# Routing of two expert layers: the two largest by sorted maximum and one replacement, and layer 3's biases added last

## The chip, the cores and the metric

The kernel runs on the eight cores of one Trainium2 chip. Each core works on its own two of sixteen batch elements; for the two mixture-of-experts layers below, no core sends anything to another. The metric is the device time in microseconds of the slowest core, as the median of several runs.

The engines have short names in the rows: PE is TensorE (matrix products), PEld its weight loads, DVE is VectorE, ACT is ScalarE, POOL is GpSimd, and SP is the engine that only issues DMAs (SPq is its queue). Each engine runs its own instructions in order; the engines meet by semaphores that are waited for and counted up.

## The reference, cut to what matters

The model has four layers, each with a cross attention and a feed-forward part. The change is in the feed-forward parts of layers 1 and 3. Both pick two of eight experts for each token (row of `x`):

```python
def _L1_ffn_ref(x, router_w, expert_bias, w1, w3, w2, sw1, sw3, sw2):
    ...
    logits = xf @ router_w.T + expert_bias
    rw, sel = jax.lax.top_k(logits, TOPK)
    rw = jax.nn.softmax(rw.astype(jnp.float32), axis=-1).astype(x.dtype)
    onehot = jax.nn.one_hot(sel, E, dtype=x.dtype)
    combine = jnp.einsum('tk,tke->te', rw, onehot)
    ...   # sum over experts of combine * FFN_e(x), plus two shared experts
def _L3_ffn_ref(x, W_experts, b_experts, W_router, b_router):
    ...
    router_logits = jnp.einsum('bsd,ed->bse', x, W_router) + b_router
    router_weights = jax.nn.softmax(router_logits, axis=-1)
    ...   # top_k(2): the weights of all but the two largest are set to zero
    expert_out = jnp.einsum('bsd,eod->bseo', x, W_experts) + b_experts
    return jnp.einsum('bseo,bse->bso', expert_out, router_weights)
```

The result of each is multiplied by a gate and added to `x`. The part of layer 3 is the last computation of the whole model.

## The kernel before

A core has 2 x 56 = 112 tokens, so `TP` is 112 and the number of token tiles, `TILES`, is 1: every loop over tiles runs once, and all routing tensors are 112 partitions by 8 experts of fp32. The stages of the model stand one after the other in the program, each in blocks that end in a barrier of all engines. The order within a block is written out by hand for each engine. `do` (class `Steps`) wraps a DVE operation so that the next one waits for its end.

`first_largest` finds the largest of eight by five DVE operations: maximum, compare with it, multiply by a ranking constant (`first_first`, 8 down to 1, so that the first of equals wins), maximum again, compare again. It gives a one-hot row.

**Layer 1** (`layer1_ffn`). PE computes the router's logits (L2140) and then the up products of the ten experts (two shared, eight routed, L2124). On DVE stand first one half of a guard on a large bias tensor for the next attention (`guard_bias`, L1298 and L1299, on `side_rows`, which DMAs fill from `in_fside`), then `routing()`: bias, `first_largest`, a masked copy, `first_largest` again, the difference of the two maxima. ACT takes its exponential (L2157), loads the table for Silu and starts on the experts (L2164). DVE then builds the shares (L2200 to L2208), and after that goes through the experts: a multiply `hidden(e)` (L2174) that waits for Silu, and from e = 4 on an `add(e - 4)` (L2182) of a scaled product to `x_tok`. From e = 2 on, a half of the guard stands in front of `hidden(e)`: tile 2 for e = 2 and 3, tile 3 for e = 4 and 5, tile 4 for e = 6 and 7, and half of tile 5 for e = 8. SP issues the loads of tiles 3 to 5 at the start of this block, behind the last experts' weights (L1263); they wait for nothing from DVE.

**Layer 3** (`layer3_ffn`). PE computes the router's logits (L2446), then with `experts(0)` the products of `x` with all eight experts, two products of 512 columns (L2457, counted by `out_done` after the second). Then it waits for the routing's result `share`, turns it (L2465), waits until ACT has moved it (L2482) and multiplies it with the eight bias rows (L2471). On DVE stand the softmax, `first_largest` twice, three operations that make `share`, then the addition of the biases' product to `x` (L2509), then for each of eight experts one operation `x += product * share` (L2519), each of which waits for the one before it. After them comes the barrier, and SP stores `x` (L340).

The names `share`, `best`, `route` and `total` are small tiles in SBUF; `ps` is PSUM, eight banks.

Of the kernel before, what the change touches and what calls it, by code (L numbers as in the profile page):

```python
# [21 lines left out]
ALU = mybir.AluOpType  # L22
ACT = mybir.ActivationFunctionType
# [89 lines left out]
def constants():  # L113

    p = np.arange(128)
    c = {}
    c["ident"] = np.eye(128)
    c["group_mask"] = ((p[:, None] % 32) // HD == np.arange(4)[None]).astype(np.float64)
    r = np.arange(TP)

    ph = np.zeros((128, 2, 2, 128))
    for f in range(2):
        for t in range(HT):
            for h2 in range(2):
                ph[f * HT + t, f, h2] = p // HD == 2 * t + h2
    c["pick_head"] = ph.reshape(128, -1)
    c["first_first"] = np.broadcast_to(8.0 - np.arange(8), (128, 8))
    pair = np.zeros((128, 2))
    pair[:TP] = r[:, None] // S == np.arange(2)[None]
    c["pair_mask"] = pair  # L130
    c["eps"] = np.full((128, 1), EPS)

    c["row_head"] = p[:, None] // (len(PRODUCTS) * HD) == np.arange(2)[None]
    c["fold"] = p[:, None] % 32 == np.arange(32)[None]
    return c
# [312 lines left out]
def own_banks(ps, first=0):  # L448

    return banks(ps, first, TILES)  # L450
# [1606 lines left out]
    project_and_add(k, w["Wo"], layer, w["bo"] if biased else None)  # L2057


def first_largest(v, do, k, values, largest, key, onehot):  # L2060

    wide = lambda z: z.unsqueeze(2).to_broadcast([TP, TILES, 8])
    do(v.tensor_reduce(largest, values, X, ALU.max))  # L2063
    do(v.tensor_tensor(key, values, wide(largest), ALU.is_equal))  # L2064
    do(v.tensor_tensor(key, key, k.c["first_first"][0:TP].unsqueeze(1).to_broadcast([TP, TILES, 8]), ALU.mult))  # L2065
    do(v.tensor_reduce(k.stat[:, 0, :], key, X, ALU.max))  # L2066
    do(v.tensor_tensor(onehot, key, wide(k.stat[:, 0, :]), ALU.is_equal))  # L2067


def load_experts(sp, k):  # L2070
# [6 lines left out]
def layer1_ffn(k, scope, upcoming):  # L2077
# [12 lines left out]
    best = k.sb("best1", [TP, 3, TILES], scope=scope)  # L2090
# [18 lines left out]
    with nc.Block() as block:  # L2109
# [44 lines left out]
        @block.scalar  # L2154
        def _(act):
            act.wait_ge(diff_ready, 1)
            act.activation(best[:, 2, :], best[:, 2, :], ACT.Exp).then_inc(ratio_ready, 1)  # L2157
            warm(act, k, ACT.Silu)
            for e in range(EXPERTS1):
                act.wait_ge(up_done, e + 1)  # L2160
                if e >= UP_BANKS:

                    act.wait_ge(down_done, e - UP_BANKS + 1)
                act.activation(hid[:, e % UP_BANKS], up_bank(e)[:, 0], ACT.Silu).then_inc(silu_done, 1)  # L2164
            warm(act, k, ACT.Sqrt)

        @block.vector
        def _(v):
            do = Steps(v, steps)

            def hidden(e):

                v.wait_ge(silu_done, e + 1)
                v.tensor_tensor(hid[:, e % UP_BANKS], hid[:, e % UP_BANKS], up_bank(e)[:, 1],  # L2174
                                ALU.mult).then_inc(hid_done, 1)

            def add(e):

                v.wait_ge(down_done, e + 1)
                if e > 0:  # L2180
                    v.wait_ge(added, e)
                v.scalar_tensor_tensor(out=k.x[:, 0, :], in0=y_of(e), scalar=share[:, e, 0:1], in1=k.x[:, 0, :],  # L2182
                                       op0=ALU.mult, op1=ALU.add).then_inc(added, 1)

            def routing():

                logits, key, one, two, rest = (route[:, i] for i in range(5))
                flat = lambda z: z.rearrange("p t e -> p (t e)")
                by_expert = lambda z: z.rearrange("p t e -> p e t")
                wide = lambda z: z.unsqueeze(1).to_broadcast([TP, E1, TILES])  # L2190
                v.wait_ge(logits_done, 1)
                do(v.tensor_tensor(logits, ps[0:TP, ROUTE_BANK, 0:E1].rearrange("p (t e) -> p t e", e=E1),
                                   w["bias"][0:TP].unsqueeze(1).to_broadcast([TP, TILES, E1]), ALU.add))
                first_largest(v, do, k, logits, best[:, 0, :], key, one)
                do(v.scalar_tensor_tensor(out=flat(rest), in0=flat(one), scalar=-FMAX / 2, in1=flat(logits),
                                          op0=ALU.mult, op1=ALU.add))
                first_largest(v, do, k, rest, best[:, 1, :], key, two)
                v.tensor_tensor(best[:, 2, :], best[:, 1, :], best[:, 0, :], ALU.subtract).then_inc(diff_ready, 1)
                v.wait_ge(ratio_ready, 1)
                do(v.tensor_scalar(best[:, 0, :], best[:, 2, :], 1.0, None, ALU.add))  # L2200
                do(v.reciprocal(best[:, 0, :], best[:, 0, :]))
                do(v.tensor_scalar(best[:, 0, :], best[:, 0, :], k.gate[:, 5:6], None, ALU.mult))
                do(v.tensor_tensor(best[:, 1, :], best[:, 2, :], best[:, 0, :], ALU.mult))
                do(v.tensor_tensor(by_expert(one), by_expert(one), wide(best[:, 0, :]), ALU.mult))
                do(v.tensor_tensor(by_expert(two), by_expert(two), wide(best[:, 1, :]), ALU.mult))
                do(v.tensor_tensor(share[:, NSH:, :], by_expert(one), by_expert(two), ALU.add))
                do(v.memset(share[:, 0:NSH, :], 1.0))
                do(v.tensor_scalar(share[:, 0:NSH, :], share[:, 0:NSH, :], k.gate[:, 5:6], None, ALU.mult))  # L2208

            upcoming.guard_bias(v, 1, 1)  # L2210
            routing()
            LAG = 4
            guarded = [(t, i) for t in range(2, GUARDS_POOL[0] + 1) for i in range(len(upcoming.halves(t, False)))]
            for e in range(EXPERTS1):
                if EXPERTS_EARLY <= e < EXPERTS_EARLY + len(guarded):
                    upcoming.guard_bias(v, *guarded[e - EXPERTS_EARLY])
                hidden(e)
                if e >= LAG:
                    add(e - LAG)
            for e in range(EXPERTS1 - LAG, EXPERTS1):  # L2220
                add(e)
# [207 lines left out]
def layer3_ffn(k, scope, C):  # L2429
# [10 lines left out]
    logits, key, one, two, share = (route[:, i] for i in range(5))  # L2440
    with nc.Block() as block:
        @block.tensor
        def _(pe):
# [5 lines left out]

            def experts(t):  # L2450

                if t >= 4:
                    pe.wait_ge(taken, 2 * E3 * (t // 2 - 1))
                elif t == 3:
                    pe.wait_ge(bias_added, 1)
# [5 lines left out]
            for t in range(min(2, TILES)):  # L2461
                experts(t)
            pe.wait_ge(shared, 1)
            for t in range(TILES):
# [9 lines left out]
            for t in range(2, TILES):  # L2474
                experts(t)

        @block.scalar
        def _(act):
# [7 lines left out]
        def _(v):  # L2486
# [12 lines left out]
            first_largest(v, do, k, logits, best[:, 0, :], key, one)  # L2499

            do(v.scalar_tensor_tensor(out=flat(share), in0=flat(one), scalar=-2.0, in1=flat(logits),  # L2501
                                      op0=ALU.mult, op1=ALU.add))
            first_largest(v, do, k, share, best[:, 0, :], key, two)
            do(v.tensor_tensor(one, one, two, ALU.add))  # L2504
            do(v.tensor_tensor(logits, logits, one, ALU.mult))
            v.tensor_scalar(share, logits, k.gate[:, 7:8], None, ALU.mult).then_inc(shared, 1)  # L2506
            v.wait_ge(bias_done, 1)
            v.wait_ge(shared, 1)
            v.tensor_tensor(k.x, k.x, own_banks(ps, 6),  # L2509
                            ALU.add).then_inc(bias_added, 1)  # L2510
            v.wait_ge(bias_added, 1)

            for t in range(TILES):
                v.wait_ge(out_done, t + 1)
                for e in range(E3):
                    if e > 0:

                        v.wait_ge(taken, t * E3 + e)
                    v.scalar_tensor_tensor(out=k.x[:, t, :],  # L2519
                                           in0=ps[0:TP, 2 * (t % 4) + e // 4, e % 4 * D:e % 4 * D + D],  # L2520
                                           scalar=share[:, t, e:e + 1], in1=k.x[:, t, :],
                                           op0=ALU.mult, op1=ALU.add).then_inc(taken, 1)


def layer3_context(k):
# [595 lines left out]
```

## Time and profile before

| | us |
|---|---|
| median of three runs (range) | 541.54 (541.11 to 542.65) |
| the profiled execution, its own time | 541.61 |
| its span, slowest core (core 7) | 539.8 |
| spans of the eight cores | 537.2 to 539.8 |
| DVE busy | 398.6 (74%) |
| PE busy | 427.2 (79%) |

The span runs from the first to the last instruction of a core; the execution's own time is 1.8 us longer, by what lies before and after. All times in the rows count from the start of the core's span. A row "idle before" tells how long the engine stood still ahead of an instruction, and which instruction or DMA of whom ended that.

### The profile page before, as it was taken

To read this page: it belongs to the slowest core of one execution; us is meant where nothing else is said; L and a number is where in the kernel's file an instruction comes from. 1 tells how busy PE (TensorE), PEld (TensorE's weight loads), DVE (VectorE), ACT (ScalarE), POOL (GpSimd) and SP (SyncE) were. 2 spreads that over 40 slices of the span, in tenths; PEclk is the share of its full clock that TensorE was granted. 3 is DMA by queue.
4 is the path that set the end of the run, shared out by engine and by line. 5 is a ranking of instruction groups with operands and counts; after the bars stand their busy time and mean duration, and the time that the engine had idled before them with its cause. 6 is when DMAs were issued, how large, how long until landed. Compare 5 with 4: busy or idle time off the path is not lost. (4 is left out here: it accounts for less than half of the span.)

```text
span 539.8 us, 10372 instructions; the slowest of 8 cores (537.2 to 539.8 us)
## 1 busy us (share of the span) xinstructions
PE 427.2 (79%) x3929; PEld 276.4 (51%) x3929; DVE 398.6 (74%) x905; ACT 280.2 (52%) x492; POOL 192.1 (36%) x213
## 2 busy tenths in 40 slices
PE   7999999998777877975374899986568778888823
PEld 3556765753234745754373587862455335454311
DVE  2665577987757697995595968746548999999954
ACT  3536245444426877853123589655437675646610
POOL 5228123620002523600031001006407899768800
PEclk9888888888776888996875699995569999999966
DMA  8702710183000152504998009500525460600000
GB/s 222 188 1 55 150 54 2 42 197 102 1 1 1 47 137 47 151 2 132 253 209 182 5 1 171 164 1 0 142 74 137 94 172 1 168 7 2 1 0 5
DMA packets 14397, 44.83 MB, mean 83 GB/s; under 512 B 2554, under 2 KB 2794, under 8 KB 14236
## 3 DMA queue, kind: packets, MB, share of 16 engines
q1 hardware_dynamic: 14348, 44.18, 33.9%
q8 instruction: 31, 0.51, 0.4%
q14 instruction: 18, 0.15, 0.1%
HBM read 25.10 MB, written 0.06 MB: 47 GB/s over the span
## 5 line engine op out<-in xcount | busy, mean ns | idle before, releaser
L2875 ACT ACTIVATE probs<-ps 125x896 f32<-125x896 f32 x48 | 43.9, 914 | 31.9 <-PE ps L2830 31.7
L2950 POOL TENSOR_TENSOR folded<-probs 125x448 f32<-125x448 f32 x48 | 54.4, 1134 | 7.4 <-ACT probs L2875 6.2
L2897 DVE TENSOR_REDUCE top<-ps 125x16 f32<-125x896 f32 x48 | 51.9, 1081 | 3.4 <-PE ps L2814 3.3
L2830 PE MATMUL ps<-own_head,minus_top_T 128*128 128x448 bf16 x96 | 26.4, 357 | 7.5 <-ACT minus_top_T L2867 7.5
L411 ACT ACT_TABLE_LOAD x18 | 23.1, 1283 | 14.5 <-PEq L1687 11.1
L1922 DVE CUSTOM_DVE_ANT_0 parts_region<-ps,side_rows,l2a_row_floor 112x1000 f32<-112x1000 f32 x16 | 20.1, 1258 | 13.8 <-PE ps L1728 13.6
L1846 ACT ACTIVATE l1a_probs_T<-ps 125x448 f32<-125x448 f32 x48 | 23.1, 547 | 13.5 <-PE ps L1743 13.5
L2909 DVE TENSOR_REDUCE sums<-folded 125x16 f32<-125x448 f32 x48 | 29.1, 607 | 0.3 <-POOL folded L2950 0.3
L2814 PEld LDWEIGHTS ps<-q_blocks,k_rows 128*128 128x128 bf16 x384 | 23.5, 98 | 10.5 <-issue 2.0
L2844 PE MATMUL ps<-probs,v_scaled 125*32 125x224 f32 x384 | 27.7, 362 | 1.2 <-POOL v_scaled L2960 1.2
L1452 POOL TENSOR_SCALAR tok_tmp<-scratch 128x500 f32<-128x500 f32 x6 | 3.6, 603 | 67.9 <-ACT scratch L1346 67.9
L2814 PE MATMUL ps<-q_blocks,k_rows 128*128 128x112 bf16 x384 | 26.7, 213 | 1.3 <-PEq L2734 1.3
L1831 ACT ACTIVATE parts_region<-parts_region,xn_T 112x1500 f32<-112x1500 f32 x16 | 24.9, 1556 | 5.5 <-DVE xn_T L1928 5.3
L1846 ACT ACTIVATE l2a_probs_T<-ps 125x448 f32<-125x448 f32 x48 | 23.1, 552 | 5.9 <-PE ps L1743 5.8
L1743 PEld LDWEIGHTS ps<-const_pack,parts_region 112*125 112x125 f32 x192 | 24.4, 197 | 2.4 <-issue 0.9
L1743 PE MATMUL ps<-const_pack,parts_region 112*125 112x112 f32 x192 | 24.6, 280 | 0.0
L602 PE MATMUL ps<-side_rows 128*32 128x320 f32 x256 | 21.8, 487 | 1.8 <-DMA side_rows<-in_ctx 1.2
L2658 POOL TENSOR_TENSOR side_rows<-side_rows,k_parts 128x500 f32<-128x500 f32 x12 | 13.7, 1138 | 26.0 <-ACT k_parts L2651 25.9
L1726 PE MATMUL ps<-k_rows,l2a_q_blocks 96*112 96x500 bf16 x48 | 20.6, 429 | 2.9 <-DVE xn_T L1922 1.5
L2040 POOL TENSOR_SCALAR l2a_mask_T<-l2a_mask_T 125x672 f32<-125x672 int32 x2 | 3.8, 1893 | 50.2 <-DMA l2a_mask_T<-in_mask_T 45.6
L2960 POOL TENSOR_TENSOR v_scaled<-v,rinv 125x128 f32<-125x128 f32 x48 | 19.4, 407 | 5.2 <-DVE rinv L2915 2.8
L662 PEld LDWEIGHTS ps<-kv_rows,q_rows 8*64 8x64 f32 x512 | 18.3, 150 | 5.6 <-issue 5.6
(416 smaller groups left out, 1151.1 us busy)
## 6 DMA issues: line engine op xcount, KB each, us to landing
k_rows<-parts_region SPq DMA_DIRECT2D x48, 187.5 KB, 11.4
k_rows<-k_parts SPq DMA_DIRECT2D x48, 187.5 KB, 3.9
side_rows<-in_fside SPq DMA_DIRECT2D x5, 656.2 KB, 19.5
experts<-in_experts SPq DMA_DIRECT2D x8, 384.0 KB, 7.5
parts_region<-in_ctxT SPq DMA_DIRECT2D x4, 750.0 KB, 6.3
side_rows<-in_fside SPq DMA_DIRECT2D x1, 1968.8 KB, 11.2
k_rows<-in_pack_l1a SPq DMA_DIRECT2D x2, 752.0 KB, 14.8
side_rows<-in_ctxT SPq DMA_DIRECT2D x2, 750.0 KB, 7.7
```

Source lines behind the costliest of these rows:

```text
L411: act.activation(k.warmed[:, k.warms:k.warms + 1], k.c["eps"] if src is None else src, func)
L602: ins = pe.matmul(ps[STRIP_ROWS * j:STRIP_ROWS * (j + 1), slot(n) + c, 0:cols], wt[:, at:at + STRIP_ROWS], src[:, j * cols:(j + 1) * cols] ...
L1743: ins = pe.transpose(ps[0:CH, T_BANK + g, j * TP:(j + 1) * TP], lg_at(t)[:, c * CH:(c + 1) * CH], k.ident[0:TP, 0:TP])
L1831: act.activation(lg_at(t), lg_at(t), ACT.Exp, bias=neg[:, u, t:t + 1], accum_out=sums[:, u, t:t + 1]).then_inc(p_ready, 1)
L1846: act.activation(pT[:, t // 2 % 2, g * GT:(g + n) * GT, t % 2 * TP:(t % 2 + 1) * TP].rearrange("p (g j) n -> p g j n", g=n), ps[0:CH, T_BA ...
L2814: ins = pe.matmul(pair_of(m)[:, a, at * TP:(at + 1) * TP], C.kx[:, n % SETS3, t, c * CH:c * CH + 128], qx[:, b, t, :], start=(at == 0), st ...
L2830: ins = pe.matmul(heads(pair_of(m)[:, a, :]), minus_T[:, m % SLOTS_S].rearrange("p a n -> p (a n)"), own_head[:, a * HEADS // 2:(a + 1) * ...
L2844: ins = pe.matmul(ps[32 * g:32 * g + 32, O_BANK, 0:GQ], vs[:, m % RING, 32 * g:32 * g + 32], pr[:, m % RING, g * GQ:(g + 1) * GQ], start=( ...
L2875: act.activation(pr[:, m % RING, :].rearrange("p (a n) -> p a n", a=2), pair_of(m)[0:CH], ACT.Exp).then_inc(exped, 1)
L2897: v.tensor_reduce(top[:, m % FOLD_RING, :].rearrange("p (a h) -> p a h", a=2), pair_of(m)[0:CH].rearrange("p a (h q) -> p a h q", q=S), X, ...
L2909: v.tensor_reduce(sums[:, m % RING, :], folded[:, m % FOLD_RING, :].rearrange("p (h q) -> p h q", h=HEADS), X, ALU.add).then_inc(sum_done, 1)
L2950: pool.tensor_tensor(folded[:, m % FOLD_RING, :].rearrange("p (h q) -> p h q", h=HEADS), z[:, :, 0:S // 2], z[:, :, S // 2:S], ALU.add).th ...
```

## The change

`first_largest` and its constant are gone. In their place stands `top_two`: the DVE's sorted maximum of eight values (`max`), a memset that overwrites places 3 to 8 of it by the most negative number, `match_replace`, which puts that number in place of the two remaining values where they are found, and one compare with the original, which gives 1 for both chosen experts at once.

```diff
-def first_largest(v, do, k, values, largest, key, onehot):
-
-    wide = lambda z: z.unsqueeze(2).to_broadcast([TP, TILES, 8])
-    do(v.tensor_reduce(largest, values, X, ALU.max))
-    do(v.tensor_tensor(key, values, wide(largest), ALU.is_equal))
-    do(v.tensor_tensor(key, key, k.c["first_first"][0:TP].unsqueeze(1).to_broadcast([TP, TILES, 8]), ALU.mult))
-    do(v.tensor_reduce(k.stat[:, 0, :], key, X, ALU.max))
-    do(v.tensor_tensor(onehot, key, wide(k.stat[:, 0, :]), ALU.is_equal))
+def top_two(v, do, values, ranked, rest, chosen):
+
+    do(v.max(ranked, values))
+    do(v.memset(ranked[:, 2:], -FMAX))
+    do(v.match_replace(rest, ranked, values, -FMAX))
+    do(v.tensor_tensor(chosen, rest, values, ALU.not_equal))
...
 def layer1_ffn(k, scope, upcoming):
...
         def _(act):
             act.wait_ge(diff_ready, 1)
-            act.activation(best[:, 2, :], best[:, 2, :], ACT.Exp).then_inc(ratio_ready, 1)
+            act.activation(route[:, 1, 0, :], route[:, 1, 0, :], ACT.Exp).then_inc(ratio_ready, 1)
...
             def routing():
...
+                logits, power, ranked, rest, chosen = (route[:, i, 0, :] for i in range(5))
+                do(v.memset(share[:, 0:NSH, 0], 1.0))
+                do(v.tensor_scalar(share[:, 0:NSH, 0], share[:, 0:NSH, 0], k.gate[:, 5:6], None, ALU.mult))
                 v.wait_ge(logits_done, 1)
...
+                do(v.tensor_tensor(logits, ps[0:TP, ROUTE_BANK, 0:E1], w["bias"][0:TP], ALU.add))
+                do(v.tensor_reduce(total[:, 0:1], logits, X, ALU.max))
+                v.tensor_scalar(power, logits, total[:, 0:1], None, ALU.subtract).then_inc(diff_ready, 1)
+                top_two(v, do, logits, ranked, rest, chosen)
                 v.wait_ge(ratio_ready, 1)
...
+                do(v.tensor_tensor(power, power, chosen, ALU.mult))
+                do(v.tensor_reduce(total[:, 0:1], power, X, ALU.add))
+                do(v.reciprocal(total[:, 1:2], total[:, 0:1]))
+                do(v.tensor_scalar(share[:, NSH:, 0], power, total[:, 1:2], k.gate[:, 5:6], ALU.mult, ALU.mult))
...
 def layer3_ffn(k, scope, C):
...
-            first_largest(v, do, k, logits, best[:, 0, :], key, one)
-
-            do(v.scalar_tensor_tensor(out=flat(share), in0=flat(one), scalar=-2.0, in1=flat(logits),
-                                      op0=ALU.mult, op1=ALU.add))
-            first_largest(v, do, k, share, best[:, 0, :], key, two)
-            do(v.tensor_tensor(one, one, two, ALU.add))
-            do(v.tensor_tensor(logits, logits, one, ALU.mult))
-            v.tensor_scalar(share, logits, k.gate[:, 7:8], None, ALU.mult).then_inc(shared, 1)
-            v.wait_ge(bias_done, 1)
+            for t in range(TILES):
+                top_two(v, do, logits[:, t, :], ranked[:, t, :], rest[:, t, :], chosen[:, t, :])
+            v.scalar_tensor_tensor(out=flat(share), in0=flat(logits), scalar=k.gate[:, 7:8], in1=flat(chosen),
+                                   op0=ALU.mult, op1=ALU.mult).then_inc(shared, 1)
             v.wait_ge(shared, 1)
-            v.tensor_tensor(k.x, k.x, own_banks(ps, 6),
-                            ALU.add).then_inc(bias_added, 1)
-            v.wait_ge(bias_added, 1)
...
+            v.wait_ge(taken, TILES * E3)
+            v.wait_ge(bias_done, 1)
+            v.tensor_tensor(k.x, k.x, own_banks(ps, 6), ALU.add).then_inc(bias_added, 1)
```

On DVE, at the end of the program (layer 3's routing, from the last operation of the softmax on), these rows stood before; `route` is logits, key, one-hot rows and share.

```order
L2498 TENSOR_TENSOR route<-route,best 112x8
L2063 TENSOR_REDUCE best<-route 112x1
L2064 TENSOR_TENSOR route<-route,best 112x8
L2065 TENSOR_TENSOR route<-route,const_pack 112x8
L2066 TENSOR_REDUCE ln_stat<-route 112x1
L2067 TENSOR_TENSOR route<-route,ln_stat 112x8
L2501 SCALAR_TENSOR_TENSOR route<-route 112x8
...
L2505 TENSOR_TENSOR route<-route 112x8
L2506 TENSOR_SCALAR route<-route,gate 112x8
L2509 TENSOR_TENSOR x_tok<-x_tok,ps 112x128
L2519 SCALAR_TENSOR_TENSOR x_tok<-ps,route,x_tok 112x128 x8
```

The rows left out there are the second `first_largest` and the sum of the two one-hot rows (L2504). In the changed kernel the same place on DVE reads:

```order
L2480 TENSOR_TENSOR route<-route,best 112x8
L2061 MAX route<-route 112x8
L2062 MEMSET route 112x6
L2063 MATCH_REPLACE route<-route 112x8
L2064 TENSOR_TENSOR route<-route 112x8
L2483 SCALAR_TENSOR_TENSOR route<-route,gate 112x8
L2493 SCALAR_TENSOR_TENSOR x_tok<-ps,route,x_tok 112x128 x8
L2499 TENSOR_TENSOR x_tok<-x_tok,ps 112x128
```

Fourteen operations between the softmax and `share` have become five, and the addition of the biases' product has moved from ahead of the eight expert additions to behind them.

On DVE in layer 1's routing, between the first half guard and the first `hidden`, these rows stood before (`first_largest` once more in the place left out):

```order
L2192 TENSOR_TENSOR route<-ps,l1f_pack 112x8
L2063 TENSOR_REDUCE best<-route 112x1
...
L2198 TENSOR_TENSOR best<-best 112x1
L2200 TENSOR_SCALAR best<-best 112x1
L2201 RECIPROCAL best<-best 112x1
L2202 TENSOR_SCALAR best<-best,gate 112x1
L2203 TENSOR_TENSOR best<-best 112x1
L2204 TENSOR_TENSOR route<-route,best 112x8
L2206 TENSOR_TENSOR share<-route 112x8
L2207 MEMSET share 112x2
L2208 TENSOR_SCALAR share<-share,gate 112x2
```

In the changed kernel they are these, `power` being the logits less their maximum, whose exponential ACT now takes for all eight experts:

```order
L2185 MEMSET share 112x2
L2186 TENSOR_SCALAR share<-share,gate 112x2
L2188 TENSOR_TENSOR route<-ps,l1f_pack 112x8
L2189 TENSOR_REDUCE total<-route 112x1
L2190 TENSOR_SCALAR route<-route,total 112x8
L2061 MAX route<-route 112x8
L2062 MEMSET route 112x6
L2063 MATCH_REPLACE route<-route 112x8
L2193 TENSOR_TENSOR route<-route 112x8
L2194 TENSOR_REDUCE total<-route 112x1
L2195 RECIPROCAL total<-total 112x1
L2196 TENSOR_SCALAR share<-route,total,gate 112x8
```

The operation that ACT waits for (L2190, before L2198) now stands fifth and not thirteenth, and the shared experts' two operations have moved from the end to the front. PE, POOL, ACT and SP issue the same operations in the same order as before in both stages. The constants' pack is 8 columns narrower (681 for 689), so every tile allocated behind it starts 32 bytes earlier in each partition.

## Rows read from the trace of the kernel before

**Rows 1.** The page: span, and each engine's busy time, share and instructions
```profile
span 539.8 us, 10372 instructions; the slowest of 8 cores (537.2 to 539.8 us)
...
PE 427.2 (79%) x3929; PEld 276.4 (51%) x3929; DVE 398.6 (74%) x905; ACT 280.2 (52%) x492; POOL 192.1 (36%) x213
```

**Rows 2.** Timeline of layer 3's end, core 7: start us, us, engine, line
```profile
527.65 3.73 PE L2457 MATMUL ps<-side_rows,xn_T 128*112 128x512 f32 x4
...
529.26 0.16 DVE L2063 TENSOR_REDUCE best<-route 112x1 f32<-112x8 f32 x1
529.46 0.17 DVE L2064 TENSOR_TENSOR route<-route,best 112x8 f32<-112x8 f32 x1
...
531.85 0.23 DVE L2506 TENSOR_SCALAR route<-route,gate 112x8 f32<-112x8 f32 x1
532.14 0.08 PEld L2465 LDWEIGHTS ps<-const_pack,route 112*8 112x8 f32 x1 [2.36 <-DVE route L2506]
...
532.74 0.47 PE L2471 MATMUL ps<-side_rows,share_T 8*112 8x128 f32 x2 [0.34 <-ACT share_T L2482]
533.25 0.29 DVE L2509 TENSOR_TENSOR x_tok<-x_tok,ps 112x128 f32<-112x128 f32 x1 [1.16 <-PE ps L2471]
533.72 3.06 DVE L2519 SCALAR_TENSOR_TENSOR x_tok<-ps,route,x_tok 112x128 f32<-112x128 f32 x8 [0.18 <-DVE x_tok L2509]
537.50 0.37 SPq L340 DMA_DIRECT2D out<-x_tok  x1
```

**Rows 3.** Timeline of TensorE alone, the last of the four pieces of L2457
```profile
530.32 1.06 PE L2457 MATMUL ps<-side_rows,xn_T 128*112 128x512 f32 x1
```

**Rows 4.** The chain that ended last: its last piece
```profile
536.42 0.35 DVE x_tok L2519
```

**Rows 5.** Timeline of VectorE in layer 2's routing, 64 wide
```profile
374.71 0.23 DVE L2370 MAX8 slot_best<-slot_logits 112x8 f32<-112x64 f32 x1
374.98 0.09 DVE L2371 MATCH_VALUE_LOAD slot_rest<-slot_best,slot_logits 112x8 f32 x1
...
375.30 0.22 DVE L2372 TENSOR_TENSOR slot_rest<-slot_rest,slot_logits 112x64 f32<-112x64 f32 x1
```

**Rows 6.** Timeline of layer 1's routing, core 7
```profile
252.41 0.17 DVE L2192 TENSOR_TENSOR route<-ps,l1f_pack 112x8 f32<-112x8 f32 x1
...
254.99 0.20 ACT L2157 ACTIVATE best<-best 112x1 f32<-112x1 f32 x1 [4.44 <-DVE best L2198]
...
256.62 0.83 ACT L2164 ACTIVATE hidden<-ps 128x224 f32<-128x224 f32 x3
256.69 0.06 DVE L2207 MEMSET share<- 112x2 f32 x1
256.79 0.23 DVE L2208 TENSOR_SCALAR share<-share,gate 112x2 f32<-112x2 f32 x1
257.06 0.68 DVE L2174 TENSOR_TENSOR hidden<-hidden,ps 128x224 f32<-128x224 f32 x2
```

**Rows 7.** Timeline of layer 1, core 7: SP's loads and VectorE's stop
```profile
252.67 2.21 SPq L1263 DMA_DIRECT2D side_rows<-in_fside  x3
...
267.53 0.55 DVE L1298 TENSOR_SCALAR tok_tmp<-side_rows 112x750 f32<-112x750 f32 x1 [6.06 <-DMA side_rows<-in_fside]
```

**Rows 8.** The same stop on core 1, the shortest of the eight
```profile
265.10 0.55 DVE L1298 TENSOR_SCALAR tok_tmp<-side_rows 112x750 f32<-112x750 f32 x1 [4.42 <-DMA side_rows<-in_fside]
```

**Rows 9.** Timeline, core 7: last products of layer 1
```profile
280.65 1.67 PE L2134 MATMUL ps<-experts,hidden 128*112 128x128 f32 x12 [2.03 <-DVE x_tok L2182]
```

**Rows 10.** Timeline, core 6: the same products
```profile
278.68 2.87 PE L2134 MATMUL ps<-experts,hidden 128*112 128x128 f32 x12 [2.03 <-DVE x_tok L2182]
```

**Rows 11.** Windows, core 7: end of layers 1 and 3; granted clock third from the right
```profile
280.00:282.00 2.00, 1.35 (x11) 1.31 (x12) 1.76 (x6) 0.52 (x2) 0.00 (x0) 1.00 1.05 195
...
528.00:532.00 4.00, 3.38 (x4) 0.69 (x3) 3.11 (x19) 0.21 (x1) 0.00 (x0) 0.53 0.00 0
```

**Rows 12.** Windows, core 6: end of layer 1
```profile
280.00:282.00 2.00, 1.55 (x8) 1.23 (x6) 0.93 (x3) 0.00 (x0) 0.00 (x0) 0.51 1.03 228
```

More of the change, by code:

```diff
@@ L126, in constants @@
     c["pick_head"] = ph.reshape(128, -1)
-    c["first_first"] = np.broadcast_to(8.0 - np.arange(8), (128, 8))
     pair = np.zeros((128, 2))
@@ L2089, in layer1_ffn @@
     route = k.sb("route1", [TP, 5, TILES, 8], scope=scope)
-    best = k.sb("best1", [TP, 3, TILES], scope=scope)
+    total = k.sb("total1", [TP, 2], scope=scope)
     share = k.sb("share1", [TP, EXPERTS1, TILES], scope=scope)
@@ L2185, in routing @@
             def routing():
[L2187 to L2190, printed above, removed]
+                logits, power, ranked, rest, chosen = (route[:, i, 0, :] for i in range(5))
+                do(v.memset(share[:, 0:NSH, 0], 1.0))
+                do(v.tensor_scalar(share[:, 0:NSH, 0], share[:, 0:NSH, 0], k.gate[:, 5:6], None, ALU.mult))
@@ L2191, in routing @@
                 v.wait_ge(logits_done, 1)
-                do(v.tensor_tensor(logits, ps[0:TP, ROUTE_BANK, 0:E1].rearrange("p (t e) -> p t e", e=E1),
-                                   w["bias"][0:TP].unsqueeze(1).to_broadcast([TP, TILES, E1]), ALU.add))
-                first_largest(v, do, k, logits, best[:, 0, :], key, one)
-                do(v.scalar_tensor_tensor(out=flat(rest), in0=flat(one), scalar=-FMAX / 2, in1=flat(logits),
-                                          op0=ALU.mult, op1=ALU.add))
@@ L2197, in routing @@
-                first_largest(v, do, k, rest, best[:, 1, :], key, two)
-                v.tensor_tensor(best[:, 2, :], best[:, 1, :], best[:, 0, :], ALU.subtract).then_inc(diff_ready, 1)
-                v.wait_ge(ratio_ready, 1)
[L2200 to L2208, printed above, removed]
+                do(v.tensor_tensor(logits, ps[0:TP, ROUTE_BANK, 0:E1], w["bias"][0:TP], ALU.add))
@@ L2439, in layer3_ffn @@
     layer_norm(k)
-    logits, key, one, two, share = (route[:, i] for i in range(5))
+    logits, ranked, rest, chosen, share = (route[:, i] for i in range(5))
     with nc.Block() as block:
@@ L2450, in experts @@
             def experts(t):
[L2452 to L2455, printed above, removed]
                 for a in range(2):
@@ L2459, in experts @@
                 ins.then_inc(out_done, 1)
-            for t in range(min(2, TILES)):
+            for t in range(TILES):
                 experts(t)
@@ L2473, in _ @@
             ins.then_inc(bias_done, 1)
-            for t in range(2, TILES):
-                experts(t)
         @block.scalar
@@ L2498, in _ @@
             do(v.tensor_tensor(logits, logits, wide(best[:, 1, :]), ALU.mult))
-            first_largest(v, do, k, logits, best[:, 0, :], key, one)
-            do(v.scalar_tensor_tensor(out=flat(share), in0=flat(one), scalar=-2.0, in1=flat(logits),
-                                      op0=ALU.mult, op1=ALU.add))
-            first_largest(v, do, k, share, best[:, 0, :], key, two)
-            do(v.tensor_tensor(one, one, two, ALU.add))
-            do(v.tensor_tensor(logits, logits, one, ALU.mult))
-            v.tensor_scalar(share, logits, k.gate[:, 7:8], None, ALU.mult).then_inc(shared, 1)
-            v.wait_ge(bias_done, 1)
+            for t in range(TILES):
+                top_two(v, do, logits[:, t, :], ranked[:, t, :], rest[:, t, :], chosen[:, t, :])
+            v.scalar_tensor_tensor(out=flat(share), in0=flat(logits), scalar=k.gate[:, 7:8], in1=flat(chosen),
+                                   op0=ALU.mult, op1=ALU.mult).then_inc(shared, 1)
             v.wait_ge(shared, 1)
-            v.tensor_tensor(k.x, k.x, own_banks(ps, 6),
-                            ALU.add).then_inc(bias_added, 1)
-            v.wait_ge(bias_added, 1)
             for t in range(TILES):
@@ L2515, in _ @@
                 for e in range(E3):
-                    if e > 0:
+                    if t * E3 + e > 0:
                         v.wait_ge(taken, t * E3 + e)
```

## The prediction

> **What bounds the kernel now.** I read the page first: DVE is busy for 398.6 of 539.8 us [rows 1], so no engine is the bound everywhere, and a saving on DVE counts only where DVE is what the end waits for. Then I read the chain that ended last. In layer 3 it is DVE all the way, up to the last expert addition, which begins at 536.42 and takes 0.35, so ends at 536.77 [rows 4]; the store is issued 0.73 us later [rows 2]. In the timeline of that stage the reader is to see three things. The fourteen small operations from 529.26 to 531.85 + 0.23 follow each other at 0.20 us (529.26, 529.46). Behind them DVE stands still for 1.16 us, because the shares go to PE, to ACT and back to PE before the biases can be added at 533.25. And PE's expert products, which began at 527.65, are done at 530.32 + 1.06 = 531.38, long before DVE wants them at 533.72 [rows 2, 3].
>
> For layer 1 I looked at what ends DVE's waits. Between the routing and the end of the stage there is one long one: at 267.53 DVE has stood still for 6.06 us until the load of `in_fside` landed [rows 7]. It is there on all eight cores, and the shortest is 4.42 us [rows 8].
>
> **The change in layer 1.** The chain before goes from the logits at 252.41 to the first `hidden` at 257.06, 4.65 us [rows 6]. In the new order the memset and the scaling of the shared experts come first: 0.10 and 0.27 us (256.69 to 256.79 to 257.06) [rows 6]. Then come the logits and the maximum at 0.20 each [rows 2], and the subtraction, which reads a scalar per partition as L2208 does, so 0.23 [rows 6]. ACT can begin the exponential at 252.41 + 0.37 + 0.40 + 0.23 = 253.41, where it began at 254.99. From its start to Silu's first use lies 1.63 us (254.99 to 256.62) [rows 6], which is a table load and doesn't change: Silu starts at 255.04, 1.58 us earlier. DVE's own part, at most four operations of `top_two` and four behind it, eight at 0.20 to 0.32, ends at about 255.1 and lies beside that. So DVE reaches its experts about 1.6 us earlier.
>
> I cost this at nothing. What hides it is the wait at 267.53 [rows 7]. The loads are issued at 252.67, and what DVE does doesn't enter into when they land. DVE will arrive 1.6 us earlier and stand still for about 7.7 us instead of 6.06; on core 1 for about 6.0 instead of 4.42 [rows 8]. `hidden(4)` and all additions to `x_tok` are queued behind that guard, so nothing of layer 1 gets past it. If this cover were gone, the gain would be the full 1.6 us.
>
> **The change in layer 3, routing.** Removed are fourteen operations at 0.20, 529.26 to 532.08, 2.82 us [rows 2]. Added are five. Three have only 64-wide neighbours in the trace: the sorted maximum takes 0.27 us from start to start (374.71 to 374.98), the match load with the replacement 0.32 (374.98 to 375.30), the compare 0.22 and a gap of 0.03 [rows 5]. Those are the upper bounds. The lower bound for each is the 0.20 of an 8-wide compare [rows 2]. The memset is 0.10 and the last one, with a scalar per partition, 0.23 and a gap of 0.04 [rows 6]. That makes 0.20 + 0.10 + 0.20 + 0.20 + 0.27 = 0.97 from below and 0.27 + 0.10 + 0.32 + 0.25 + 0.27 = 1.21 from above. I take 1.05, nearer to the 8-wide rows because the element count is the same. `share` is ready at about 530.3 (530.5 at worst).
>
> Taken alone that would let the first expert addition start at about 530.35. It can't: `out_done` is counted after the second product of 512 columns, and PE ends at 531.38 [rows 3]. DVE answers PE 0.04 us after its end (L2471 ends at 532.74 + 0.47 = 533.21, L2509 starts at 533.25 [rows 2]), so the first addition starts at **531.42**, where it started at 533.72. The price of `top_two` is therefore covered by 1.1 us of PE's work, and neither bound above moves the sum. PE runs in this stage at the lower of its two levels (granted clock 0.53 in 528 to 532 [rows 11]), and nothing ahead of it changes, so I leave its time as it is.
>
> By the Trainium skill (VectorE: DVE Perf Modes, The TRN2 errata), an fp32 tensor_tensor of N elements takes (N+151)/0.96 ns. That gives 166 ns at 8 and 224 ns at 64, and the rows show 0.17 and 0.22 [rows 2, 5]. By the same page's table of 58 + FD cycles it would be 69 ns at 8, and five operations would cost some 0.4 us instead of 1.05; the rows side with the first, and since PE covers either, the sum would be the same.
>
> **The change in layer 3, biases.** The eight additions take 533.72 to 536.77, 3.05 us [rows 2, 4], so they end at 531.42 + 3.05 = 534.47. Then DVE waits for its own last addition and for a count of PE's that has long been reached. The row before the first L2519 has just such a pair of waits, and shows 0.18 us [rows 2]. The addition of the biases takes 0.29 [rows 2]. End: 534.47 + 0.18 + 0.29 = **534.94**. Before it was 536.77. The gain is **1.83 us**.
>
> The path of the shares through PE and ACT, 532.14 to 533.25 before, 1.11 us [rows 2], now starts behind the expert products at about 531.40 and ends at 532.5. It is wanted at 534.65, so it has 2.1 us of cover from the eight additions. The barrier and the store follow as before. The stage is the same on all cores, so the slowest stays the slowest.
>
> The sum: the profiled execution took 541.61 us of its own and 539.8 of span, 0.07 above the median of 541.54. From the median, 541.54 - 1.83 = **539.7 us**, 0.34% less.
>
> **Rivals.**
> *Layer 1 pays too.* If on the slowest core the load landed before DVE comes, the 1.6 us would count, and the time would be about 538.1. For it: a wait is only as long as the DMAs make it. Against it: it decides only from a landing 6.06 us earlier on core 7, and the shortest wait of all is 4.42 [rows 7, 8]. A landing that is earlier by less gives the same gain to both kernels. Chance 0.08.
>
> *The expert products are ready earlier than the record says.* Ends of products are modelled. If `out_done` came by 530.35, the routing alone would set the start and the gain would be 1.83 + 1.07 = 2.9: 538.6 us. Against it: the four pieces begin 0.85 us apart, and the last begins at 530.32 [rows 3], so it can't have been done then. Only a higher clock in this stage could do it, and the rows show the lower one [rows 11]. Chance 0.05.
>
> *Part of the gain goes back in layer 1's tail.* The last twelve products of layer 1 take 1.67 us on core 7, at a granted clock of 1.00, and 2.87 us on core 6, at 0.51 [rows 9 to 12]. DVE's last additions wait for them. Since PE's early products move 1.6 us forward and its idle time before 267.53 grows, core 7 may fall into core 6's case. That costs up to 1.2 us: 540.9. Against it: PE's restart is tied to the same landing as before. By the Trainium skill (TensorE: Matmul & The Clock Gate, What's actually happening), the low clock is the default and activity releases it; a longer idle stretch by that rule brings no lower level than the low one PE restarts at anyway. Chance 0.15. With it I count a gap or reaction in layer 3 that is dearer than I took.
>
> *Slower.* The load that DVE waits for lands later. It takes 252.67 to 267.5, 14.9 us [rows 7], with all tiles behind the narrower constants now 32 bytes earlier, the destination `side_rows` among them. No row prices a start 32 bytes off; the bounds are nothing and whatever 14.9 us can grow by, and either sign is possible. Each 10% costs or gives 1.5 us at that wait. To end on the slower side it must eat 1.83 and 1.62 more, so grow by 23%: 543.2 and above. Nothing in the trace speaks for that much. Chance 0.05.
>
> **How the numbers follow.** A measurement of this kernel can tell about 0.3%, 1.62 us, from no change, so faster means below 539.92. The forecast has 0.67, and lies only 0.2 us below that line, with three runs before that spread over 1.5 us. Of its 0.67 I give 0.40 to faster and 0.27 to the same. The two rivals with more gain add 0.13 to faster. Of the 0.15 for a part given back all but 0.02 is the same. Faster 0.55, same 0.39, slower 0.06. The range reaches down to both larger gains, 538.0, and up to the part given back with half a microsecond of spread, 541.3.
>
> **What the profile after would show.** The first L2493 starts 0.04 us behind the end of PE's expert products, and not behind `share`; the record of the wait names PE. The last piece of the chain is the addition of the biases at 0.18 us behind the eighth L2493, and it doesn't wait for PE. The time from the first `MAX8` to the end of `share` is 0.97 to 1.21. In layer 1 the exponential begins about 1.6 us earlier against L2188, and DVE's wait for `in_fside` is about 1.6 us longer on each core. I am wrong if that wait doesn't grow, if the expert products are not what the first addition waits for, or if the tail of layer 1 on the slowest core has become longer.

## The result

The changed kernel takes 540.10 us in the median of 20 runs, the kernel before 541.53 of as many. The ratio is 0.9971, with a 95% interval of 0.9957 to 0.9984: 1.57 us less (0.87 to 2.33), where 1.83 was forecast. In some executions the cores of one die run at another clock than the rest; ratios and intervals leave these out, so the ratio isn't quite the quotient of the two medians (0.9974). The gain is small: the prediction called a time faster only below 539.92 us, and the median lies just above that line. But the whole interval lies below 1, so there is a gain.

This is the end of layer 3 in the timeline of the changed kernel, core 7, with the columns of [rows 2]:

```profile
529.83 3.73 PE L2441 MATMUL ps<-side_rows,xn_T 128*112 128x512 f32 x4
...
531.25 0.17 DVE L2480 TENSOR_TENSOR route<-route,best 112x8 f32<-112x8 f32 x1
531.45 0.17 DVE L2061 MAX8 route<-route 112x8 f32<-112x8 f32 x1
...
531.69 0.06 DVE L2062 MEMSET route<- 112x6 f32 x1
531.79 0.09 DVE L2063 MATCH_VALUE_LOAD route<-route 112x8 f32 x1
531.87 0.15 DVE L2063 MATCH_REPLACE8 route<-route 112x8 f32<-112x8 f32 x1
532.05 0.17 DVE L2064 TENSOR_TENSOR route<-route 112x8 f32<-112x8 f32 x1
532.25 0.23 DVE L2483 SCALAR_TENSOR_TENSOR route<-route,gate 112x8 f32<-112x8 f32 x1
...
533.68 3.05 DVE L2493 SCALAR_TENSOR_TENSOR x_tok<-ps,route,x_tok 112x128 f32<-112x128 f32 x8 [1.20 <-PE ps L2441]
...
534.10 0.47 PE L2455 MATMUL ps<-side_rows,share_T 8*112 8x128 f32 x2 [0.34 <-ACT share_T L2464]
536.77 0.29 DVE L2499 TENSOR_TENSOR x_tok<-x_tok,ps 112x128 f32<-112x128 f32 x1
537.79 0.37 SPq L339 DMA_DIRECT2D out<-x_tok  x1
```

The reader is to see that DVE has the shares at 532.48, stands still for 1.20 us until 533.68, and that what ends this is PE's expert products (L2441), which end at 529.83 + 3.73 = 533.56. (That end is modelled by the profile. PE's next product, which turns the shares, is recorded from 533.36, some 0.2 us before it.) The biases' product is done at 534.57 and is asked for at 536.77. From the first expert product to the store is 537.79 - 529.83 = **7.96 us**; before it was 537.50 - 527.65 = **9.85** [rows 2]. So the stage is 1.89 us shorter. On the eight cores it is 9.85 to 9.86 before. After, it is 7.95 to 7.96 on seven, and 7.87 on core 3, where PE's products took 3.65 us and not 3.73. So this stretch is a much finer measure than the whole time, and I use it for every experiment below.

The chain that ended last says the same, in order of time:

```profile
529.98 3.60 PE ps L2441 x4
...
533.68 0.36 DVE x_tok L2493
...
536.77 0.29 DVE x_tok L2499
```

All small DVE operations of the routing have left the chain.

Layer 1, core 7, columns as in [rows 6, 7]:

```profile
252.46 0.06 DVE L2185 MEMSET share<- 112x2 f32 x1
...
252.82 0.17 DVE L2188 TENSOR_TENSOR route<-ps,l1f_pack 112x8 f32<-112x8 f32 x1
252.91 2.08 SPq L1262 DMA_DIRECT2D side_rows<-in_fside  x3
...
253.48 0.21 ACT L2154 ACTIVATE route<-route 112x8 f32<-112x8 f32 x1 [2.91 <-DVE route L2190]
...
255.11 0.59 ACT L2161 ACTIVATE hidden<-ps 128x224 f32<-128x224 f32 x2
255.56 0.68 DVE L2171 TENSOR_TENSOR hidden<-hidden,ps 128x224 f32<-128x224 f32 x2 [0.52 <-ACT hidden L2161]
...
268.57 0.55 DVE L1297 TENSOR_SCALAR tok_tmp<-side_rows 112x750 f32<-112x750 f32 x1 [8.61 <-DMA side_rows<-in_fside]
...
281.55 2.87 PE L2131 MATMUL ps<-experts,hidden 128*112 128x128 f32 x12 [2.03 <-DVE x_tok L2179]
```

From the first operation of the routing to the first `hidden` it is 255.56 - 252.46 = 3.10 us, where it was 4.65 [rows 6]: 1.55 less. And the wait for `in_fside` is 8.61 us, where it was 6.06 [rows 7].

The profiled execution of the changed kernel happens to have a span of 540.1 us, longer than the 539.8 of the one before [rows 1]. The rows tell why, and that it isn't the change: on core 7 the load of tile 3 took 268.57 - 252.91 = 15.7 us from its issue, and 14.9 before, and the last twelve products took 2.87 us, 1.67 before [rows 9]. A single profile can't show a gain of 1.6 us in the whole span; it can show it in a stage.

### The profile page after: what moved, and what is told of

The parts are those of the page before. It is cut to its first block and busy times, and to the rows that moved or that the text cites. A ratio compares the mean times of both kernels' runs of the same rounds, so it can differ in the third digit from the quotient of the medians.

```text
span 540.1 us, 10357 instructions; the slowest of 8 cores (534.7 to 540.1 us)
## 1 busy us (share of the span) xinstructions
PE 430.6 (80%) x3929; PEld 276.7 (51%) x3929; DVE 395.4 (73%) x889; ACT 280.5 (52%) x492; POOL 192.2 (36%) x213
## 5 line engine op out<-in xcount | busy, mean ns | idle before, releaser
L331 PE MATMUL ps<-pick_rows 128*128 128x512 bf16 x57 | 20.7, 507 | 3.8 <-PEq L278 2.0
```

## The experiments

Ratios are against the kernel before, run on the same chip beside it. "Stage" is the stretch from the first expert product of layer 3 to the store, 9.85 us before and 7.96 after.

### Layer 3 alone, and layer 1 alone

The first kernel has the new `layer3_ffn` with the old `layer1_ffn`, the second the new `layer1_ffn` with the old `layer3_ffn`. The core of the first one's edit, against the changed kernel; the second undoes layer 3's part of the change in the same way:

```diff
             def routing():
...
-                top_two(v, do, logits, ranked, rest, chosen)
+                first_largest(v, do, k, logits, best[:, 0, :], key, one)
...
+                first_largest(v, do, k, rest, best[:, 1, :], key, two)
```

> Layer 3 as changed (routing and biases last), layer 1 as before. Theory A (all of the gain is layer 3's, because the first expert addition now waits for the expert products and not for the shares and biases; layer 1's gain is lost in the wait for in_fside): 1.9 us less than before, ratio 0.9965, the same as the whole change. Theory B (both stages pay for the VectorE operations they lose, and part of layer 3's gain is lost): clearly less gain than the whole change, about 0.8 us, ratio 0.9985.

> Layer 1's routing as changed, layer 3 as before. Theory A: no change, ratio 1.000; in the profile VectorE comes to its wait for in_fside about 1.5 us earlier and the wait is longer by that, apart from when the load lands. Theory B: about 0.8 to 1.5 us less, ratio 0.9985 to 0.997.

Layer 3 alone: 0.9962 (0.9945 to 0.9978), stage 7.95 to 7.96 us on six cores, 7.88 on core 4 and 7.65 on core 0. Layer 1 alone: **1.0007** (0.9984 to 1.0031), stage 9.71 to 9.73. The gain is layer 3's. Theory B's 0.9985 for the first is outside its interval; for the second its lower figure of 0.8 us just fits the interval's end, its 1.5 us doesn't.

Core 0 of the first kernel is a useful exception. In its timeline:

```profile
524.48 3.43 PE L2461 MATMUL ps<-side_rows,xn_T 128*112 128x512 f32 x4
...
528.02 3.06 DVE L2513 SCALAR_TENSOR_TENSOR x_tok<-ps,route,x_tok 112x128 f32<-112x128 f32 x8 [0.89 <-PE ps L2461]
```

The products took 3.43 and not 3.73 us, as the granted clock rose during them. The rows are windows of 4 us from the products' start, first core 0, then core 2 of the same kernel; the clock is the third number from the right. 0.50 is the lower of its two levels, 1.2 GHz, throughout, and 0.62 a part of the window at the higher one:

```profile
524.40:528.40 4.00, 3.66 (x8) 1.29 (x7) 2.19 (x13) 0.46 (x2) 0.00 (x0) 0.62 0.00 0
```

```profile
525.10:529.10 4.00, 3.98 (x7) 1.21 (x6) 1.94 (x13) 0.21 (x1) 0.00 (x0) 0.50 0.00 0
```

DVE's wait went from 1.20 to 0.89, and the stage from 7.96 to 7.65: by the same 0.3 us. Whatever PE saves there, the end gets. Before the change it didn't. In the kernel with layer 1 alone changed, whose layer 3 is the old one, core 0 had products as quick as that:

```profile
521.08 3.36 PE L2456 MATMUL ps<-side_rows,xn_T 128*112 128x512 f32 x4
```

Its stage is 9.72 us all the same; on its other cores, whose products took 3.70 to 3.73, it is 9.71 to 9.73.

### Layer 3's two edits, one at a time

Routing alone (`top_two` in place of `first_largest`, the biases still first):

```diff
-            first_largest(v, do, k, logits, best[:, 0, :], key, one)
...
+                top_two(v, do, logits[:, t, :], ranked[:, t, :], rest[:, t, :], chosen[:, t, :])
```

> Layer 3's routing alone is changed; its biases are still added ahead of the experts, and layer 1 is as before. Removed: nine VectorE operations, 1.8 us. Theory A: the shares are ready 1.75 us earlier, but PE can turn them only behind the expert products, so the bias addition starts 1.1 us behind the end of those and the first expert addition 0.46 us behind that: stage shorter by 0.5 to 0.7 us. Theory B (each operation counts): 1.8 us.

Ratio 0.9983 (0.9963 to 1.0002), stage 8.87 to 8.90 us on six cores, so 0.96 less, and 8.73 on cores 3 and 6, where the products took 3.67 us. Theory B's 1.8 is not there; theory A's 0.5 to 0.7 was too low. Its timeline:

```profile
527.35 3.73 PE L2465 MATMUL ps<-side_rows,xn_T 128*112 128x512 f32 x4
...
529.77 0.23 DVE L2509 SCALAR_TENSOR_TENSOR route<-route,gate 112x8 f32<-112x8 f32 x1
...
530.87 0.39 PE L2473 MATMUL ps<-const_pack,route 112*8 112x112 f32 x1
...
532.14 0.29 DVE L2513 TENSOR_TENSOR x_tok<-x_tok,ps 112x128 f32<-112x128 f32 x1 [2.14 <-PE ps L2479]
532.46 3.05 DVE L2523 SCALAR_TENSOR_TENSOR x_tok<-ps,route,x_tok 112x128 f32<-112x128 f32 x8
```

The shares are there at 530.00, and PE can turn them only behind its expert products (recorded until 531.08; the turn is recorded from 530.87). The bias addition is 4.79 us behind the first product, where it was 5.60 [rows 2]: 0.81 less. The other 0.15 is a gap between it and the first expert addition, to which I come below.

Biases last alone (`first_largest` kept):

```diff
-            v.tensor_tensor(k.x, k.x, own_banks(ps, 6),
-                            ALU.add).then_inc(bias_added, 1)
-            v.wait_ge(bias_added, 1)
...
+            v.wait_ge(taken, TILES * E3)
+            v.wait_ge(bias_done, 1)
+            v.tensor_tensor(k.x, k.x, own_banks(ps, 6), ALU.add).then_inc(bias_added, 1)
```

> Layer 3's biases are added last, its routing and layer 1 are as before. Theory A: the first expert addition starts right behind the shares (at 0.04 us, instead of 1.64 us behind them) and the bias addition costs 0.33 at the end: stage shorter by 1.3 us, and the expert products are no longer waited for. Theory B (the bias product and its path only move from one place of the end to another): no gain.

Ratio 0.9978 (0.9961 to 0.9995), stage 8.57 to 8.59 us: 1.26 less. Theory A holds to 0.04 us. In its timeline the first addition follows the shares at once:

```profile
533.73 0.23 DVE L2500 TENSOR_SCALAR route<-route,gate 112x8 f32<-112x8 f32 x1
534.00 3.05 DVE L2509 SCALAR_TENSOR_TENSOR x_tok<-ps,route,x_tok 112x128 f32<-112x128 f32 x8
...
537.09 0.29 DVE L2515 TENSOR_TENSOR x_tok<-x_tok,ps 112x128 f32<-112x128 f32 x1
```

The two gains, 0.96 and 1.26, make 2.22, and together the edits give 1.89. They don't add up: the gap of 0.15 is in both, and with the shares early and the biases out of the way the additions run into the end of the expert products.

### Expert products counted one by one

```diff
-                ins.then_inc(out_done, 1)
+                    ins.then_inc(out_done, 1)
...
-                v.wait_ge(out_done, t + 1)
                 for e in range(E3):
+                    if e % 4 == 0:
+                        v.wait_ge(out_done, 2 * t + e // 4 + 1)
```

> The changed kernel, but each of the two products of 512 columns counts out_done, and VectorE waits for the first before experts 0 to 3 and for the second before experts 4 to 7. In the changed kernel the first expert addition starts 3.85 us behind the first product, and the shares are ready 1.15 us before. Theory A (the expert products set the start of the additions): the first addition starts behind the shares, about 1.1 us earlier, the fifth finds its product ready (products end 3.73 us behind their start, the fifth is asked for 4.3 us behind it), and the end comes 1.1 us earlier: 3.0 us less than the kernel before, ratio 0.9945. Theory B (the start is set by something else, or the ends of products in the record are too early): no change against the changed kernel, ratio 0.9965.

Ratio **0.9941** (0.9928 to 0.9954), stage 6.86 to 6.87 us on all eight cores: 1.09 less than the changed kernel's 7.96. Theory A again. The first addition starts 1.17 us earlier against the first product (2.68 for 3.85), and the eight additions take 0.08 us longer (3.13 for 3.05), because a wait now stands ahead of the fifth. On cores 0, 3 and 5 the products took 3.36 to 3.49 us and the stage is no shorter there: they no longer set it. In its timeline the shares end at 529.34 and the first addition starts at 529.37:

```profile
529.11 0.23 DVE L2483 SCALAR_TENSOR_TENSOR route<-route,gate 112x8 f32<-112x8 f32 x1
529.37 3.13 DVE L2494 SCALAR_TENSOR_TENSOR x_tok<-ps,route,x_tok 112x128 f32<-112x128 f32 x8
...
532.54 0.29 DVE L2500 TENSOR_TENSOR x_tok<-x_tok,ps 112x128 f32<-112x128 f32 x1
```

### The place of the tiles

The changed kernel, with the unused constant kept:

```diff
+    c["first_first"] = np.broadcast_to(8.0 - np.arange(8), (128, 8))
```

> The changed kernel with the unused constant first_first kept in the pack, so that every tile behind it starts at its old place, 32 bytes later. Theory A: the place makes no difference, the same time as the changed kernel, ratio 0.9965. Theory C (the shift costs or gives something at the loads, which hides or makes up part of the change): another ratio than that by 0.002 or more, and a wait for in_fside in layer 1 that ends earlier or later than in the changed kernel on most cores.

Ratio 0.9961 (0.9933 to 0.9989). That is 0.0010 from the changed kernel's 0.9971, with an error of 0.0031, so the whole time can't tell a shift worth up to 2.2 us from nothing. Closer measures show none: the stage is 7.95 to 7.96 us on five cores, as without the constant, and shorter only on the three where PE's products were quicker (3.37 to 3.60 us). The waits for `in_fside` are 4.51 to 7.45 us with a mean of 6.3, and 4.92 to 8.61 with a mean of 6.4 in the changed kernel. And the kernel with layer 3 alone changed kept the constant and has the gain.

### How deep layer 1's cover is

The changed kernel with 20, and with 60, more operations in the routing:

```diff
                 top_two(v, do, logits, ranked, rest, chosen)
+                for _ in range(20):
+                    do(v.tensor_tensor(chosen, rest, logits, ALU.not_equal))
```

> The changed kernel with twenty more small VectorE operations of 0.20 us in layer 1's routing, 4.0 us in all, which compute nothing new. Theory A (the wait for in_fside hides what comes before it, 4.9 to 8.6 us of it on the eight cores of the changed kernel): the wait is 4 us shorter and nothing else changes, ratio 0.9965 against the kernel before. Theory B (VectorE's time in the routing counts): 4 us more than the changed kernel, ratio 1.004.

> As the run with twenty more operations, but sixty, 12.0 us. Theory A: the cover is used up. The wait for in_fside is gone, and what lies over its length, some 12 - 6 to 7 = 5 to 6 us, is paid; ratio about 1.007. Theory B: 12 us more than the changed kernel, ratio 1.0185.

Four microseconds more: ratio 0.9979 (0.9962 to 0.9996), where the changed kernel has 0.9971 (0.9957 to 0.9984). Theory B's 1.004 is excluded. First the line on DVE's wait for the load, from the view of waits, of core 7 of the changed kernel (us, times, longest):

```profile
DVE tok_tmp L1297 <- DMA side_rows<-in_fside: 8.6, 1, 8.6
```

And the same line of core 0 of the kernel with the delay:

```profile
DVE tok_tmp L1297 <- DMA side_rows<-in_fside: 3.5, 1, 3.5
```

Over the eight cores the wait has a mean of 6.4 us in the changed kernel and 2.6 with the delay: 3.8 of the 4.0 us went into it.

Twelve microseconds more: 1.0082 (1.0055 to 1.0110), 4.4 us above the kernel before. DVE no longer waits for a load of `in_fside` on any of the eight cores. In the timeline of core 4 the guard of tile 3 follows `hidden` at once:

```profile
254.43 11.97 DVE L2193 TENSOR_TENSOR route<-route 112x8 f32<-112x8 f32 x60
...
271.38 0.39 DVE L2171 TENSOR_TENSOR hidden<-hidden,ps 128x224 f32<-128x224 f32 x1
271.68 0.74 DVE L1297 TENSOR_SCALAR tok_tmp<-side_rows 112x750 f32<-112x750 f32 x1
```

Against the changed kernel 4.4 + 1.6 = 6.0 us of the 12 are paid, with an error of 1.7, and as many are hidden; the mean wait was 6.4. The cover is real, and it ends about where the trace says.

### Loading tile 3 first

In layer 1's block, SP's load of tile 3 of `in_fside` ahead of the last four experts' weights:

```diff
+            upcoming.load_bias(sp, SIDE_EARLY, SIDE_EARLY)
             load_late(sp, EXPERTS_NEXT, EXPERTS1 - EXPERTS_EARLY)
...
-        for t in range(SIDE_EARLY, HT - 2):
+        for t in range(SIDE_EARLY + 1, HT - 2):
```

> The changed kernel, with layer 1's load of tile 3 of in_fside issued ahead of the last four experts' weights and not behind them. Tile 3 then comes before VectorE asks for it, and what ends last is the landing of tile 4, whose place in the queue is the same. Theory A: the wait moves to tile 4, is shorter, and the stage ends 1 to 2 us earlier; the rest is as in the changed kernel: 3 to 4 us less than the kernel before, ratio 0.9935. If no wait on a load were left, layer 1's routing would also pay its 1.5 us. Theory D (the stage is bound by how many bytes the loads bring, in whatever order): ratio as the changed kernel's, 0.9965.

> The kernel before, with the same reordering of loads. Against the changed kernel with the reordering it differs by the whole change. Theory A: if a wait on a load is left behind tile 3, that difference is layer 3's 1.9 us alone, and this kernel is 1 to 2 us less than the kernel before, ratio 0.997; if none is left, the difference is 1.9 + 1.5 = 3.4 us. Theory D: ratio 1.000.

> The changed kernel with both: each expert product counted by itself in layer 3, and tile 3 loaded first in layer 1. Theory A: the gains add, 1.1 us more than the reordering alone, about 4.5 us less than the kernel before, ratio 0.9915. Theory D: as the run with the two products counted apart, ratio 0.994.

With it the changed kernel has 0.9925 (0.9909 to 0.9942), the kernel before 0.9955 (0.9940 to 0.9971), and the changed kernel with the products counted apart 0.9922 (0.9890 to 0.9953), with 537.04 us the lowest median of all. Theory D is out: the order of the loads is worth 0.0045 to the kernel before, 2.4 us (1.6 to 3.2), where 1 to 2 had been expected. In the changed kernel (core 0) the wait has moved to tile 4:

```profile
261.02 0.55 DVE L1297 TENSOR_SCALAR tok_tmp<-side_rows 112x750 f32<-112x750 f32 x1 [0.23 <-DMA side_rows<-in_fside]
...
269.49 0.55 DVE L1297 TENSOR_SCALAR tok_tmp<-side_rows 112x750 f32<-112x750 f32 x1 [4.14 <-DMA side_rows<-in_fside]
```

So a wait is left, on all eight cores of both kernels, and layer 1's routing is still covered. The two reordered kernels differ by 0.0030, 1.6 us; with the errors of both, 0.0007 to 0.0053. Layer 3's 1.9 us lies in that, the 3.4 us with layer 1's share does not. The last kernel's interval is too wide to tell 1.1 us from it; its stage is 6.87 us, so that gain is there.

## Why the prediction was right, and where it missed

**Layer 1 is worth nothing.** Shown, by layer 1 alone (1.0007) and by the delay of 4 us that costs nothing to be seen. The size of what is hidden, 1.6 us, was 1.55. That the wait would be about 1.6 us longer on each core can't be read from two profiles: on core 7 it grew by 2.55 us, on core 0 not at all, because the loads themselves land some 1 to 3 us apart from core to core and execution to execution. The mean over many profiles does show it. In the four kernels with layer 1's old routing (before, layer 3 alone, layer 3's routing alone, biases last alone) the mean wait of the eight cores is 5.3, 4.5, 4.3 and 5.0 us, and in three with the new one (changed, layer 1 alone, constant kept) 6.4, 6.4 and 6.3. The means of these are 4.78 and 6.34, which is 1.56 us longer.

**The price of `top_two`.** From the start of the sorted maximum to the end of the shares 532.48 - 531.45 = 1.03 us, in the bounds of 0.97 to 1.21 and near the 1.05 taken. The 8-wide replacement with its match load takes 0.26 from start to start and the maximum 0.24 (531.45, 531.69), about halfway between the lower bound of 0.20 and the 64-wide rows' 0.32 and 0.27 [rows 5]. It didn't matter, as the prediction said: 1.20 us of waiting lie behind it.

**The first expert addition waits for the expert products.** Shown three ways: by the record of the wait, by core 0's higher clock, and by counting the products one by one, which gives 1.09 us. It starts 3.85 us behind the first product, where 3.77 was worked out. The answer to PE was taken as 0.04 us and is 0.12. The chain shows there a step of 0.02 us of DVE's queue (L2488, the wait for `out_done`) with 0.03 and 0.05 around it, and the kernel with the products counted apart shows the same three pieces at the wait that it has ahead of the fifth addition. That two waits one behind the other are the reason is not shown: ahead of L2509 before, two stood as well, the late one first, and the answer came after 0.04.

**The addition of the biases at the end.** Here a term was wrong. I took 0.18 us ahead of it, from the pair of waits ahead of the first L2519 [rows 2]; it is 0.04. PE's count has long been reached (534.10 + 0.47 = 534.57), the eighth L2493 ends at 533.68 + 3.05 = 536.73, and the addition starts at 536.77. The pair of waits was not what that row showed. In the kernel with layer 1 alone changed, layer 3's code is the same as before, and yet the gap is gone:

```profile
532.28 0.29 DVE L2508 TENSOR_TENSOR x_tok<-x_tok,ps 112x128 f32<-112x128 f32 x1 [1.17 <-PE ps L2470]
532.60 3.05 DVE L2518 SCALAR_TENSOR_TENSOR x_tok<-ps,route,x_tok 112x128 f32<-112x128 f32 x8
```

532.57 to 532.60 is 0.03. The gap was on all eight cores before and is on none of the eight here, and the stage is 9.71 to 9.73 and not 9.85. It is gone with layer 3's routing alone too, and it is there, 0.18 us on all eight cores, in the kernel before with tile 3 loaded first. So it is there in both kernels whose DVE program up to this place is the old one, and gone in both that have nine operations fewer ahead of it, in either layer. (Of layer 1's routing the two lists ahead of the prediction leave out one row each: L2205 before, and L2064, the compare of `top_two`, after. It has 22 operations before and 13 after.) That the gap goes with where the instructions lie is a guess, and its cause stays open.

The two misses in layer 3, 0.08 too little and 0.14 too much, left the sum at 1.83 for 1.89 in the stage. That they nearly cancel is luck. The whole measured 1.57, which its interval can't tell from either.

**The chances.** The prediction gave most, 0.55, to a time below 539.92 us, and 0.39 to the same; 540.10 is the second. The parts that it names add up to 0.53 and 0.40, with 0.02 not placed, and not quite to these figures.

**The rivals.** Products ready earlier than recorded: no; DVE starts 0.11 to 0.12 us behind their recorded end, on the cores with quicker products too. (The four pieces of them begin 0.97, 0.85 and 0.85 us apart, and not all 0.85; the last one's start, which the argument used, is right.) Layer 1 pays too: no. Part given back in layer 1's tail: this was named as a sign of being wrong, and on the slowest core of the profile it came true, 2.87 us for 1.67. But the last twelve products took 2.5 us or more on four of eight cores in the changed kernel and on two before, and on four with layer 3's routing alone and on four with the biases last alone, whose layer 1 is the old one. It comes and goes without the change. On core 7 of the changed kernel's profile it did cost: DVE's last additions wait up to 0.50 us each for PE, and from the landing of tile 3 to the first operation of the next stage it is 17.0 us, where it was 16.1. In the mean of the eight cores that stretch is 16.2 us before, 16.3 in the changed kernel and 16.0 with layer 1 alone, so the change gives nothing back there that can be seen. The loads' new place: no effect that can be seen.

## What to carry to other kernels

When a chain at the end of a stage is shortened, look for the work that was always done in time and ask when it ends: here PE's products were early by 2.3 us, and after the change they set the start. Then count them in smaller pieces. A saving ahead of a longer wait on a load that doesn't depend on it was worth nothing here, however sure it is in the trace; the cheap proof is to put more work there and see when the time begins to rise. The gain there lay in the order of the loads. For gains of 0.3% compare one stretch of a stage between two fixed instructions, which repeats to 0.03 us where PE's clock is the same, and not the spans, which move by 1 to 2 us with the loads.

## What the runs showed of the hardware

- MAX8 over 8 elements takes 0.17 us, over 64 elements 0.23 [rows 5]; the match load and the replacement 0.09 and 0.15 over 8 elements.
- The same DVE instructions had a gap of 0.18 us between two of them on all eight cores in two programs and of 0.03 in two others, with only earlier code of that engine changed. The cause is open.
- One load of 656 KB on the same queue landed 11 to 16 us behind its issue, depending on core and execution, with all eight cores loading at once.
